# Sums of squares of a Mamba step: eight accumulating one-column matmuls in place of two and two GpSimd additions

## What was changed

`square_sum` and its semaphore are gone. `square_rows` waits for ScalarE's squares themselves and sums all four tiles in the bank, four accumulating products for each half of the tokens.

```diff
@@ def square_rows(i):  (TensorE)
-                    pe.wait_ge(pool_sq, 2 * (i + 1))
+                    pe.wait_ge(act_sq, i + 1)
                     pe.wait_ge(dve_gm, min(i + 2, STEPS))
                     for c in range(2):
-                        last = nc.tensor.matmul(TB[:, 3 * P + c:3 * P + c + 1], sq[:, 0, c * P:(c + 1) * P],
-                                                ones[:, 0:1], start=True, stop=True)
+                        for m in range(XT):
+                            last = nc.tensor.matmul(TB[:, 3 * P + c:3 * P + c + 1], sq[:, m, c * P:(c + 1) * P],
+                                                    ones[:, 0:1], start=m == 0, stop=m == XT - 1)
                     last.then_inc(pe_out, 1)
@@ GpSimd
-                def square_sum(i):
-
-                    pool.wait_ge(act_sq, i + 1)
-                    nc.gpsimd.tensor_tensor(sq[:, 0:2], sq[:, 0:2], sq[:, 2:4], ALU.add).then_inc(pool_sq, 1)
-                    pool.wait_ge(pool_sq, 2 * i + 1)
-                    nc.gpsimd.tensor_tensor(sq[:, 0], sq[:, 0], sq[:, 1], ALU.add).then_inc(pool_sq, 1)
-
...
-                    if i:
-                        square_sum(i - 1)
...
                 gated(STEPS - 1)
-                square_sum(STEPS - 1)
```

More of the change, by code:

```diff
@@ L497, in build @@
         names = ("pe_conv act_tap dve_chain dve_conv act_xc pe_gate act_sg pe_g dve_gm pe_xt act_xt pool_xd "
-                 "pool_xe pool_r pe_l act_e dve_m pe_y dve_y pe_off dve_off dve_g pool_g pe_ef act_ef act_efw act_sq pool_sq "
+                 "pool_xe pool_r pe_l act_e dve_m pe_y dve_y pe_off dve_off dve_g pool_g pe_ef act_ef act_efw act_sq "
                  "pe_out dve_out pool_w").split()
@@ L501, in build @@
         (pe_conv, act_tap, dve_chain, dve_conv, act_xc, pe_gate, act_sg, pe_g, dve_gm, pe_xt, act_xt, pool_xd,
-         pool_xe, pool_r, pe_l, act_e, dve_m, pe_y, dve_y, pe_off, dve_off, dve_g, pool_g, pe_eft, act_eft, act_efw, act_sq, pool_sq,
+         pool_xe, pool_r, pe_l, act_e, dve_m, pe_y, dve_y, pe_off, dve_off, dve_g, pool_g, pe_eft, act_eft, act_efw, act_sq,
          pe_out, dve_out, pool_w) = (q[n] for n in names)
```

## The computation

```python
# B, S, INTER = 4, 256, 4096; NHEADS = 64; HEADDIM = 64; NGROUPS = 8; HIDDEN = 256
gate = hidden_states @ Wz
...
y = ys.transpose(1, 0, 2, 3) + D[None, None, :, None] * x
scan_out = y.reshape(B, S, INTER)
g = scan_out * silu(gate)
var = jnp.mean(jnp.square(g), axis=-1, keepdims=True)
normed = g * lax.rsqrt(var + EPS) * norm_w
return normed @ Wout
```

## The kernel as it stood

| | |
|---|---|
| median of 3 runs | 1366.74 us (1365.78 to 1367.95) |
| span of the profiled execution | 1365.8 us |
| PE / PEld / DVE / ACT / POOL busy in the span | 87 / 73 / 70 / 49 / 53% |
| mean busy in 20 us of the Mamba stage (120 to 740 us) | PE 18.27, DVE 16.90, ACT 13.35, POOL 18.42 us |
| granted TensorE clock in that stretch | 1.00 in all but two of 31 windows of 20 us |
| L878, first and last start | 124.1 and 738.3 us, 32 times |
| L872, mean of 29 (150 to 820 us) | 889 ns |
| L855, shortest / median / longest | 692 / 1525 / 2937 ns |
| PE L602 waiting for POOL L797 (150 to 820 us) | 5.7 us in all |

### Profiler output for the unedited kernel

The page is one execution under the profiler, slowest core; times in us unless marked ns, Lnnn a source line. Parts: engine busy times, 40 slices in busy tenths (PEclk is TensorE's granted clock), DMA queues, the critical chain, the costliest instruction groups (busy, mean ns, idle before and its releaser), DMA issues. The chain is left out here.

```text
span 1365.8 us, 21618 instructions
## 1 busy us (share of the span) xinstructions
PE 1187.4 (87%) x7721; PEld 1002.9 (73%) x7721; DVE 957.6 (70%) x2040; ACT 672.6 (49%) x1298; POOL 721.4 (53%) x603
## 2 busy tenths in 40 slices
PE   5379989999899999989994789999598999699997
PEld 1268878878787888878873567888487777488886
DVE  3868888888888888888885366553756666455555
ACT  2257676667667577667661323221354444431211
POOL 0368999899998999999885210000413233200001
PEclk9589999999999999999997799999687777799999
DMA  7011001010100101000003502200300000600000
GB/s 263 1 40 40 1 17 40 17 39 1 54 2 16 40 2 54 2 17 1 1 1 92 145 0 64 64 1 1 112 1 1 1 1 1 176 4 1 1 1 31
DMA packets 43409, 46.00 MB, mean 34 GB/s; under 512 B 2455, under 2 KB 36463, under 8 KB 43303
## 3 DMA queue, kind: packets, MB, share of 16 engines
q1 hardware_dynamic: 43303, 44.61, 11.0%
HBM read 43.51 MB, written 1.10 MB: 33 GB/s over the span
## 5 line engine op out<-in xcount | busy, mean ns | idle before, releaser
L187 PE MATMUL bank<-hT_hi,halves 128*128 128x256 f32 (+4 forms) x820 | 273.7, 334 | 25.4 <-DVEq L847 23.4
L188 PE MATMUL bank<-hT_lo,halves 128*128 128x256 f32 (+4 forms) x820 | 256.4, 313 | 0.0
L189 PE MATMUL bank<-hT_hi,halves 128*128 128x256 f32 (+4 forms) x820 | 255.0, 311 | 0.0
L842 DVE SCALAR_TENSOR_TENSOR arena<-bank,arena 128x255 f32<-128x255 f32 (+2 forms) x576 | 232.7, 473 | 13.6 <-ACT arena L680 12.3
L855 DVE TENSOR_TENSOR arena<-arena 128x512 f32<-128x512 f32 x128 | 189.9, 1524 | 45.9 <-ACT arena L703 41.2
L187 PEld LDWEIGHTS bank<-hT_hi,halves 128*128 128x128 f32 (+3 forms) x820 | 155.8, 190 | 53.4 <-DVEq L847 38.2
L188 PEld LDWEIGHTS bank<-hT_lo,halves 128*128 128x128 f32 (+3 forms) x820 | 155.9, 190 | 10.7 <-issue 1.7
L189 PEld LDWEIGHTS bank<-hT_hi,halves 128*128 128x128 f32 (+3 forms) x820 | 155.2, 189 | 11.4 <-issue 2.6
L770 POOL TENSOR_TENSOR halves<-const,la_r 128x512 fp32r<-128x512 f32 x128 | 153.9, 1203 | 11.7 <-POOLq L322 11.7
L770 POOL TENSOR_TENSOR halves<-const,arena 128x512 fp32r<-128x512 f32 x128 | 146.6, 1145 | 0.0
L680 ACT ACTIVATE arena<-bank,arena 128x256 f32<-128x256 f32 x192 | 94.9, 575 | 98.5 <-PE bank L189 98.5
(11 more groups left out here) (257 smaller groups left out, 2556.8 us busy)
## 6 DMA issues: line engine op xcount, KB each, us to landing
arena<-in_L_attn_Wx SPq DMA_DIRECT2D x8, 512.0 KB, 3.5
arena<-in_L_attn_Wz SPq DMA_DIRECT2D x8, 512.0 KB, 4.9
arena<-in_L_attn_Wout SPq DMA_DIRECT2D x8, 512.0 KB, 3.8
mod<-mod_rows SPq DMA_DIRECT2D x4, 1024.0 KB, 5.4
arena<-in_L_wmod SPq DMA_DIRECT2D x2, 1536.0 KB, 10.4
arena<-in_L_ffn_w_gate SPq DMA_DIRECT2D x4, 704.0 KB
arena<-in_L_ffn_w_up SPq DMA_DIRECT2D x4, 704.0 KB
arena<-in_L_ffn_w_down SPq DMA_DIRECT2D x4, 704.0 KB
```

What stands on the lines that cost most here:

```text
L187: nc.tensor.matmul(out, left[0], right[0], start=first, stop=False)
L188: nc.tensor.matmul(out, left[0], right[1], start=False, stop=False)
L189: return nc.tensor.matmul(out, left[1], right[0], start=False, stop=last)
L842: nc.vector.scalar_tensor_tensor(out=acc[:, p_, m % 2, sh:], in0=pair_of(i, p_)[:, (m % 2) * S:(m % 2 + 1) * S - sh], scalar=conv_w[:, ct, ...
```

## On the chip

Change in run time: +2.7%.

The changed kernel takes 1404.21 us (median of 4 runs, 1403.33 to 1409.76) against 1367.35 us for the kernel before on the same chip (4 runs, 1365.78 to 1368.48): ratio 1.0271, 95% interval 1.025 to 1.0293. The forecast was 1404 us.

A forecast was written before the change was run, and what follows sets the result against it. TensorE and VectorE, handing each other the lead in the Mamba stage, were taken to set the pace. 32 steps of 1.32 us added 42 us, less 5 us of relief: 1404 us, range 1394 to 1413 us.

The forecast's parts named there:

- the added products lie on the path whole: Mamba stage: twelve weight loads, 1.32 us a step, all fall between the scan products and VectorE's copy L878.
- The size, 32 times 1.32 us: Mamba stage: twelve weight loads 0.11 us apart are 1.32 us a step; over 32 steps, +42 us.
- neither wait behind the products absorbs them: VectorE's waits, 1.12 us before L878 and 1.45 us before L855, absorb nothing; the same TensorE queue delays the exponential.
- GpSimd's 2.03 us a step: GpSimd work removed per step (1.30 + 0.73 us), mostly lengthening its existing 2.96 us wait for VectorE's L872.
- The relief of 5 us: Steps with the weight split: late GpSimd lengthens VectorE's L872; 29 x 0.2 = 6 us at most, 5 us given back.
- GpSimd's next products still cover them: VectorE's masks L855: GpSimd's next products move up into the gap and still cover the second pair, denying 1.6 us a step.
- The way to a faster kernel that was named: Freed GpSimd time leaves L855's second pair alone: 1.6 us a step back, about 1356 us; faster by over 0.2%: chance 0.05.

## Looking back

### Why the prediction was right

The change makes the kernel 37 us slower because twelve more weight loads of 0.111 us stand at the end of TensorE's work in each of 32 steps, behind the last scan products, where the next step's start waits for them. The block of the squares grew from 0.61 to 1.95 us. With those products put in and GpSimd's additions kept, a step without other GpSimd work went from 20.18 to 21.51 us, and the kernel took 1422.9 us.

- That the added products lie on the path whole, held: VectorE's wait for them went from 1.12 to 2.46 us, and its next wait, for the exponential, stayed at 1.45 us.
- The size, 32 times 1.32 us, held: 1.34 us a step. It followed from four loads in the trace, at 0.11 us each, since a one-column product costs what its weight load costs. With two, four and eight products in a step and no additions the kernel took 1355.6, 1369.1 and 1404.2 us.
- That neither wait behind the products absorbs them, held in three steps of four. In the step behind the weight split the wait for the exponential took up the first four loads: with four products and no additions it stayed at 20.15 us, the time with two.
- That GpSimd's 2.03 us a step mostly lengthen a wait, held: its wait for VectorE's add of the off-diagonal part grew from 2.96 to 7.67 us. Taking the additions out alone gave 10.4 us, not 32 x 2.03 = 65 us.
- The relief of 5 us was put on the wrong instruction. VectorE's add of the off-diagonal part (mean 889 ns) was to get shorter; its mean stayed at 876 ns, and in the step named for it, the one behind the weight split, it grew from 1.39 to 1.60 us. What got shorter are the masks, 189.9 to 173.8 us over the span. This is what the prediction had turned down with the sentence that GpSimd's next products still cover them: they do in the plain step (3.03 us before, 2.96 us after for the second pair), but not in the two steps of four with other GpSimd work, where the pair went from 3.88 to 2.82 us (scaling of the output weights) and from 4.07 to 2.01 us (weight split). The stage shows 31 x 1.34 - 34.0 = 7.5 us of relief. Taking the additions out alone made it 10.3 us shorter, of which 2.4 us are a low-clock stretch that the kernel before has: about 8 us. The other half of the masks' 16.1 us is no gain: it lies in low-clock steps, which are longer and not shorter, and with 64 columns in each product and no such stretch the masks take 181.7 us.
- The clock was put at nothing. In the profiled runs it cost 2.4 us in the stage of the kernel before (one stretch; 83.46 us for four steps in place of 81.02 us) and about as much in that of the changed kernel (five stretches, about 0.5 us each). That the two cancel in the difference is chance.
- So the near hit of 1404.2 on 1404 us is partly luck. The relief was 2.5 us larger than assumed, and 1.8 us in the other direction lie ahead of the first step, in a part that varies from run to run.
- The way to a faster kernel that was named, masks freed of GpSimd's work, is real and was too small to win: with the additions out and the two products left it gave 10 us against the 42 us of the loads.

The strongest rival to the cause was the clock: five stretches of about 3.5 us at 0.5 in the steps of the changed kernel, one before. With 64 columns instead of one in each product all five are gone, the stage takes 645.8 us instead of 648.2 us, and the kernel takes 1406.1 us. That total has a long low-clock stretch behind the stage in it (17 us instead of 3.4 us), worth some 6 us, which no run here explains. What stays open is by which of two ways the late products delay the next step: TensorE's own queue, or VectorE's copy that waits for them. With the eight products moved ahead of the gate projection, into TensorE's idle time and away from that copy, the kernel took 1357.9 us, which fits both.

### What to carry to other kernels

Price a thin product by its weight load: eight one-column fp32 products of 128 x 128 weights are 16 loads and 1.95 us, and with 64 columns each VectorE's wait for them was 2.51 us in place of 2.46 us. So additions moved from an engine that waits to TensorE pay only where TensorE waits. Then ask where that is: with the same eight products behind the output products, ahead of a product that waits for VectorE, the kernel took 1357.9 us instead of 1404.2 us, close to the 1355.6 us with six of them left out. Read TensorE's idle time on the rows of the weight loads too: they showed 1.3 us a step, those of the matmuls 0.9 us, and 1.5 us came back, part of it perhaps by shorter masks.

### What the runs showed of the hardware

- A VectorE operation on two operands in SBUF took 0.69 us at its shortest and 1.52 us beside GpSimd's work (2.94 us at the longest, beside the weight split), while the convolution steps, with one operand in PSUM, kept their pace (twelve in 4.88 or 4.89 us, each 462 to 486 ns) whatever GpSimd did. The Trainium skill, "GPSIMD Engine Reference", section "1. Specifications", names contention with VectorE instructions that have two SBUF inputs; the traces agree, and show what it is worth: 190 us of masks in one kernel and 158 us in another with the same mask instructions.
- The granted clock fell from 1.0 to 0.5 right at or behind sixteen one-column matmuls, in five to ten places over about 28 steps, although TensorE's row is full there, and once behind four of them. With 64 columns in each matmul it did not fall once in these steps; nor did it with the sixteen placed between wide products.
- What a stretch at half clock of about 3.5 us costs depends on what it shifts: nothing where it delayed masks out of GpSimd's busiest time (steps of 22.37 and 22.43 us with and without it), 0.5 us in the changed kernel (21.92 and 21.45 us), and 2.4 us over four steps in the kernel before (83.46 and 81.02 us).
